# Delta layer: where the output products and residual sums stand in the order of a round, and M X ahead of the transposes

## The diff under test

It changes only ORDER. The attn and z pieces of the round before leave the stretch ahead of the levels and stand in levels 1 to 4, ahead of or between the two X pieces; z.2' moves from between the two inverse pieces into level 4; in all six levels Y comes ahead of T.

```diff
-            proj.3 sq.3 root.1 qkT.0 qkT.1 copy.3 attn.0' A.0 kh.1 kk.0 attn.1' MnT.0 qkT.2 qkT.3 qkA.0 z.0' M.0 W0.0 attn.2' z.1' kk.1 attn.3' MnT.1 M.1 W0.1
-            T.1.0 Y.1.0 T.1.1 Y.1.1 X.1.0 X.1.1
-            T.2.0 Y.2.0 T.2.1 Y.2.1 X.2.0 X.2.1
-            T.3.0 Y.3.0 T.3.1 Y.3.1 X.3.0 X.3.1
-            T.4.0 Y.4.0 T.4.1 Y.4.1 X.4.0 X.4.1
-            T.5.0 Y.5.0 T.5.1 Y.5.1 X.5.0 X.5.1
-            T.6.0 Y.6.0 T.6.1 Y.6.1 inverse.0 z.2' inverse.1 z.3'""")
+            proj.3 sq.3 root.1 qkT.0 qkT.1 copy.3 A.0 kh.1 kk.0 MnT.0 qkT.2 qkT.3 qkA.0 M.0 W0.0 kk.1 MnT.1 M.1 W0.1
+            Y.1.0 T.1.0 Y.1.1 T.1.1 attn.0' X.1.0 z.0' X.1.1
+            Y.2.0 T.2.0 Y.2.1 T.2.1 attn.1' X.2.0 z.1' X.2.1
+            Y.3.0 T.3.0 Y.3.1 T.3.1 attn.2' X.3.0  X.3.1
+            Y.4.0 T.4.0 Y.4.1 T.4.1 z.2' attn.3' X.4.0 X.4.1
+            Y.5.0 T.5.0 Y.5.1 T.5.1 X.5.0 X.5.1
+            Y.6.0 T.6.0 Y.6.1 T.6.1 inverse.0 inverse.1 z.3'""")
```

## What the kernel has to compute

```python
def _L0_attn_ref(x, Wq, bq, Wk, bk, Wv, bv, Wa, ba, Wb, bb, Wg, bg, Wo, bo):
    # x is 8 x 1024 x 512, C = 128
    q = x @ Wq + bq
    kr = x @ Wk + bk
    k = kr / jnp.maximum(jnp.linalg.norm(kr, axis=-1, keepdims=True), 1e-12)
    v = x @ Wv + bv
    alpha = jax.nn.sigmoid(x @ Wa + ba)
    beta = jax.nn.sigmoid(x @ Wb + bb)
    gate = jax.nn.sigmoid(x @ Wg + bg)
    def step(S, inp):
        q_t, k_t, v_t, a_t, b_t, g_t = inp
        Sk = jnp.einsum('bij,bj->bi', S, k_t)
        S_new = a * (S - b * (Sk[:, :, None] * k_t[:, None, :])) + b * (v_t[:, :, None] * k_t[:, None, :])
        o = jnp.einsum('bi,bij->bj', q_t, S_new) * g_t
        return (S_new, o)
    ...
    return o @ Wo + bo
x = _layernorm(x + _L0_attn_ref(x, ...), axis=-1)
```

## Where the time went without the edit

| | |
|---|---|
| median of 3 runs | 2498.21 us |
| the profiled execution's own time | 2494.1 us |
| its span in the profile | 2492.3 us |
| TensorE busy | 2407.4 us, 97% |
| VectorE busy | 1678.7 us, 67% |
| ScalarE busy | 1169.6 us, 47% |
| GpSimd busy | 667.4 us, 27% |

### One profiled run, no edit

The page is one execution under the profiler, slowest core; times in us unless marked ns, Lnnn a source line. Parts: engine busy times, 40 slices in busy tenths (PEclk is TensorE's granted clock), DMA queues, the critical chain, the costliest instruction groups (busy, mean ns, idle before and its releaser), DMA issues.

```text
span 2492.3 us, 37474 instructions
## 1 busy us (share of the span) xinstructions
PE 2407.4 (97%) x12383; PEld 1962.6 (79%) x12383; DVE 1678.7 (67%) x3181; ACT 1169.6 (47%) x2225; POOL 667.4 (27%) x1090
## 2 busy tenths in 40 slices
PE   6999999999967999999999999999999999999997
PEld 5878787787856888888888888888888878888886
DVE  3667677767767667666675766667666676666666
ACT  3333333333324443534344443444433577777775
POOL 2223323232321111120211112111121125555555
PEclk8999999999989999999999999999999999999999
DMA  5111212021241010020200202002021222333322
GB/s 132 52 68 40 94 67 101 34 101 67 77 140 59 1 68 35 17 84 0 83 18 17 84 0 101 0 17 84 0 101 46 75 95 102 106 114 121 113 84 68
DMA packets 100655, 166.28 MB, mean 67 GB/s; under 512 B 18356, under 2 KB 21428, under 8 KB 100468
## 3 DMA queue, kind: packets, MB, share of 16 engines
q1 hardware_dynamic: 96560, 163.69, 19.4%
q10 hardware_dynamic: 4036, 1.84, 0.3%
HBM read 115.18 MB, written 50.33 MB: 66 GB/s over the span
## 4 chain that ended last, share of the span: by engine, by line
PE 66%; DVE 1%; POOL 1%; issue 0%; ACT 0%; POOLq 0%; DVEq 0%
PE quant_bank L1436 7%; PE quant_bank L1438 7%; PE quant_bank L1437 7%; PE quant_bank L1826 6%; PE quant_bank L1828 6%; PE quant_bank L1827 6%; PE quant_bank L1463 5%; PE quant_bank L1464 5%; PE quant_bank L1465 5%; PE quant_bank L1453 3%; PE quant_bank L1482 2%; PE quant_bank L1484 2%; PE quant_bank L1483 2%; PE quant_bank L1843 1%; PE quant_bank L1494 1%; PE quant_bank L1425 1%
## 5 line engine op out<-in xcount | busy, mean ns | idle before, releaser
L1305 ACT ACTIVATE quant_g_hi<-quant_bank,kept_beta,kept_gamma 128x512 fp32r<-128x512 f32 x192 | 150.6, 784 | 395.6 <-PE quant_bank L1453 395.6
L1277 POOL TENSOR_SCALAR quant_var<-quant_mv 128x1 f32<-128x1 f32 x256 | 56.9, 222 | 1006.2 <-DVE quant_mv L1352 1006.2
L1436 PE MATMUL quant_bank<-kept_W_hi,quant_h_hi 128*128 128x512 f32 x768 | 305.4, 398 | 0.3 <-DVE quant_h_lo L1341 0.3
L1437 PE MATMUL quant_bank<-kept_W_lo,quant_h_hi 128*128 128x512 f32 x768 | 303.5, 395 | 0.0
L1438 PE MATMUL quant_bank<-kept_W_hi,quant_h_lo 128*128 128x512 f32 x768 | 303.4, 395 | 0.0
L1350 DVE BATCH_NORM_STATS2 quant_stats<-quant_bank 128x6 f32<-128x512 f32 x192 | 133.9, 698 | 196.4 <-PE quant_bank L1438 196.4
L1791 DVE TENSOR_TENSOR mlp_g_lo<-quant_bank,mlp_g_hi 128x512 fp32r<-128x512 f32 x256 | 176.4, 689 | 105.4 <-ACT quant_bank L1728 105.3
L1727 ACT ACTIVATE mlp_g_hi<-quant_bank,mlp_b 128x512 fp32r<-128x512 f32 x256 | 177.3, 693 | 70.7 <-PE quant_bank L1828 63.6
L1463 PE MATMUL quant_bank<-quant_g_hi,kept_W_hi 128*128 128x512 f32 x512 | 205.2, 401 | 0.0
L1464 PE MATMUL quant_bank<-quant_g_hi,kept_W_lo 128*128 128x512 f32 x512 | 202.5, 396 | 0.0
L1465 PE MATMUL quant_bank<-quant_g_lo,kept_W_hi 128*128 128x512 f32 x512 | 202.4, 395 | 0.0
(11 more groups left out here) (257 smaller groups left out, 5953.6 us busy)
## 6 DMA issues: line engine op xcount, KB each, us to landing
delta_x_in<-L_attn_x_d SPq DMA_DIRECT2D x16, 1024.0 KB, 9.4
delta_x_res<-L_attn_x_d SPq DMA_DIRECT2D x16, 1024.0 KB, 7.6
x_d<-delta_z SPq DMA_DIRECT2D x16, 1024.0 KB, 5.2
kept_x_in<-x_d SPq DMA_DIRECT2D x16, 1024.0 KB, 5.3
quant_y<-x_d SPq DMA_DIRECT2D x16, 1024.0 KB, 5.4
x_d<-quant_y SPq DMA_DIRECT2D x16, 1024.0 KB, 4.3
mlp_x_in<-x_d SPq DMA_DIRECT2D x16, 1024.0 KB, 10.5
mlp_x_res<-x_d SPq DMA_DIRECT2D x16, 1024.0 KB, 6.7
```

The source lines that it names most:

```text
L1305: nc.scalar.activation(g_hi[m][:, k, :], tr[k][:, :], ACT.Gelu, bias=beta[:, b, k:k + 1], scale=gamma[:, b, k:k + 1])
L1436: mm(out, x_hi, W_hi[2 * b][:, k, :], start=False, stop=False, skip_group_check=True)
L1437: mm(out, x_hi, W_lo[2 * b][:, k, :], start=False, stop=False, skip_group_check=True)
```

## Measured

Change in run time: +1.5%.

The kernel after took 2533.48 us (2532.64 to 2536.04) where the kernel before took 2496.93 in the same comparison: 36.5 us more, ratio 1.015, 95% interval 1.0136 to 1.0165. The spans of the two profiled executions are 2531.7 and 2492.3 us.

What follows compares the result with a forecast made beforehand. TensorE, working through its list in order, was taken to bound: 2.8 us lost in levels less 0.2 and 0.3 back, 2.3 us in each of 15 rounds, 34 us, shaded to 2526 us; range 2507 to 2541.

Steps and rivals of the forecast that it cites:

- The stretch gives little back: Ahead of the levels: four output products hold TensorE 3.3 us, but taking them away saves only about 0.2 us a round.
- A product costs 0.35 us in a level: Levels 1 to 4: an output product between the X products delays the second pair's X product, 0.35 us in each level.
- The sum with the residual, z, between the two additions of levels 1 and 2 costs 0.7 us more each: Levels 1 and 2: VectorE's 0.68 us z addition makes the second pair's addition wait, 0.7 us more in each.
- M X first gives 0.3 us a round: All six levels: L comes some 0.2 us sooner, transposes later, Z then binds; 0.05 us saved a level, 0.3 in all.
- Moving the third sum, z.2, away from the end of the levels gives nothing: End of the levels: z.2 leaves, but TensorE is soon busy there with transposes and KS, so no gain.

## Review

### Why the prediction was right in its time, and where its steps missed

The time was forecast at 2526 us, between 2507 and 2541, and slower; it came to 2533.48. The main cause was the one forecast: ahead of the levels the output products (0.8 us of TensorE each) stood where TensorE otherwise waits and cost almost nothing, in the levels they stand in the chain. The clearest numbers: with M X first in both kernels and only products and sums in other places, the stretch ahead of the levels (from VectorE's scan of A to the second pair's first M X, median of 13 rounds) takes 6.60 us with all four products in it and 6.57 us with none, levels 1 to 4 together 7.78 us without them and 10.69 us with them, and the kernels 2490.35 and 2533.48 us.

**The stretch gives little back: right.** The prediction said that of the 3.3 us of the four products the stretch would give back 0.2; the trace shows 0.10. It argued that the second pair's masked copy waits out GpSimd's product of qkT and A, which starts at an eviction on whose path no moved piece lies. With that product held back until the copy was done, the copy took 0.30 us instead of 1.25 and the kernel after 2520.57 us instead of 2533.48. The Trainium skill, SBUF — State Buffer, Who interferes with whom, says of such a pair: a VectorE instruction with two SBUF inputs contends with a GpSimd instruction that reads SBUF, and whichever starts first blocks the other. This case agrees: the copy with mask and source both in SBUF took 1.25 us beside GpSimd's product, and a masked copy with its source in PSUM, which with the product held back ran beside it, took 0.30. But GpSimd is only the last of the stretch's bounds. With the product held back in both kernels the stretch is still only 0.38 us shorter for the change, and the change still costs 30.4 us. TensorE's waits of 0.63, 0.64, 0.42 and 0.52 us ahead of the last one stay as they are in the kernel after: they are for evictions and copies, a chain that holds no output product. Putting two products back into the first two of these waits left the stretch at 6.58 us and took 25.2 us off the kernel.

**A product costs 0.35 us in a level: wrong, 0.5 to 0.7.** Against levels of 1.95 us with M X first, levels 3 and 4 with a product take 2.55 and 2.45 us, and taking the product out of levels 1 and 2 shortened them by about 0.7 each. The step that failed followed only the second pair, whose X product TensorE had been waiting for anyhow. The first pair had hardly any slack: in one level of the trace before, its X product started at 312.03 us, right behind the second M X, its addition ended at 312.52 + 0.29 = 312.81 and its next transposes started at 312.92. Timeline of the kernel before:

```profile
312.52 0.29 DVE L720 TENSOR_TENSOR delta_XZ<-delta_p_pair,delta_XZ 128x128 f32<-128x128 f32 x1
312.92 0.28 PE L923 MATMUL delta_p_small<-kept_ident,delta_XZ 128*128 128x128 f32 x1
```

A product ahead of both pushes the first pair's addition by its full length, so that TensorE first waits for it (0.16 us) and then has both pairs' transposes and M X still to do. Work that had overlapped the first pair's latency now stands in line.

**The sum with the residual, z, between the two additions of levels 1 and 2 costs 0.7 us more each: wrong, about 0.2.** In levels 1 and 2 the second addition does come 0.81 us behind the first, but TensorE has the first pair's M X and transposes to do meanwhile. Level 2 with z and no product took 2.11 us against 1.94 without either. Both sizes were misjudged, the product's too small and z's too large, and that the two errors cancel is luck: 2.8 us forecast for four levels without the swap; measured with it, 2.42 us over those of before, or 10.69 - 7.78 = 2.91 over those with the swap alone.

**M X first gives 0.3 us a round: half right, and not beside the products.** Alone it brings 0.11 us a level instead of the 0.05 forecast, but the end of the round loses 0.27 us, as the last transposes' eviction of 256 columns (0.38 us) then ends right ahead of the last product: 4.8 us for the kernel in all. With products in levels 1 to 4 it costs instead: with the transposes put first again the kernel after took 2530.14 us, 3.3 us less, and a round 45.34 us instead of 45.57. I had expected 3 us the other way; that levels 3 and 4 lose 0.14 and 0.04 us is measured, what makes it wasn't isolated.

**Moving the third sum, z.2, away from the end of the levels gives nothing: nearly.** With the transposes first, the end takes 1.41 us with z.2 there and 1.42 without; with M X first 1.68 and 1.58. In level 4, where it went, it stands ahead of both additions, and that level is no longer than level 3 without a sum (2.45 and 2.55 us).

In sum: 0.2 + 0.3 back and 2.8 lost, 2.3 us a round forecast; 2.39 us measured over 13 rounds, by medians -0.10 in the stretch, +2.42 in levels 1 to 4, -0.12 in level 5, +0.17 at the end. The prediction shaded its own sum (34 us, 2531 us by the time of before) to 2526 in case the stretch gave more back. It did not. The lower clock told in the last section, some 3 us in the profiled execution, was no part of it.

### What to carry to other kernels

A piece of work that fills a wait can be nearly free, and looks like a burden on the busiest engine all the same: here four products of 0.8 us cost 0.03 us together in one place and 0.5 to 0.7 us each in another. Before moving it, ask what the engine would do at that point without it, and follow each of the chains that the new place delays, not only the one that binds now. TensorE's busy share (97% before, 95% after, with nearly the same busy time) told neither; the Trainium skill, Perfetto Trace Analysis, Identifying the Most-Contended Engine, calls it not a good measure of how close a kernel is to roofline, as matmuls are pipelined. In this trace the matmuls do overlap: those issued 0.23 us apart count 0.40 us each. Where a VectorE copy with both inputs in SBUF meets a long GpSimd instruction that reads SBUF, the order in which they start is worth a trial: one wait on GpSimd took 5.6 us off the kernel before.

### What the runs showed that I had not expected

The waits may have a second price. In the profiled execution after, TensorE's granted clock falls to half (1.2 of 2.4 GHz) in level 1 of rounds 6, 11 and 13, which then takes 3.9 us instead of 2.8 to 2.9; the kernel before shows full clock from 80 to 680 us. Windows of the kernel after (us; busy us of each engine; granted clock, DMA share, GB/s):

```profile
310.00:316.00 6.00, 4.31 (x27) 3.32 (x26) 3.85 (x11) 2.62 (x8) 1.15 (x3) 1.00 0.00 0
316.00:319.20 3.20, 1.88 (x14) 1.48 (x14) 2.14 (x5) 0.28 (x1) 3.20 (x4) 0.97 0.00 0
319.20:322.60 3.40, 3.40 (x14) 2.78 (x12) 1.53 (x5) 0.28 (x1) 0.81 (x1) 0.53 0.00 0
```

and the output product of that level in the timeline, 0.78 us for its first matmul where 0.47 is usual:

```profile
319.21 0.78 PE L1017 MATMUL delta_p_pj<-delta_wo_hi,delta_ogT_hi 128*128 128x512 f32 x1
```

Ahead of the fall TensorE was busy 1.88 of 3.20 us. That alone doesn't tell the rounds apart: over the same 3.20 us ahead of level 1 it was busy 1.87 or 1.88 us in the other ten rounds too, whose level 1 ran at full clock. The three cost this execution some 3 x 1.0 us. With the products in the levels and the transposes first it showed in two of rounds 1 to 13, with two products put back in one, with GpSimd's product held back in none. In the kernels with all products ahead of the levels it showed in none of these rounds. So the change seems to bring it, but why it comes in some rounds and not in others stays open. In both kernels the clock also falls at the start, in the last rounds and behind them (after: 721 to 802 us, with breaks), and at the end. Over the whole execution its mean is 0.990 before and 0.986 after; an estimate from that, as if all time went with the clock, is 2531.7 x 0.014 - 2492.3 x 0.010 = 10.5 us at most of the 39.4 us between the two profiled executions. The larger part is the longer levels at full clock.
